# A graph kernel's edge stage: GpSimd gates the gathered rows in four products and two sums instead of one product and one sum

## The diff under test

The product over [128, 4, 3, 128] becomes four over [128, 3, 128], one for each gathered set of rows. The sum over [128, 4, 128] becomes two over [128, 2, 128], each of which waits for the products of its two sets. The counts that the semaphores are waited for follow.

```diff
                 def gate(u, s):
                     pool.wait_ge(u_in[s], (u - s) * 32 + 64)
                     pool.sem_inc(pool_hop, 1)
-                    c = u_hc[s][:, :, 0:U].rearrange("p k (t d) -> p k t d", t=3)
-                    g.tensor_tensor(c, c, u_hc[s][:, :, MULT:MULT + 3].unsqueeze(3).to_broadcast([P, 4, 3, P]),
-                                    ALU.mult).then_inc(u_scaled, 1)
-                    pool.wait_ge(u_scaled, u + 1)
-                    pool.sem_inc(pool_hop, 1)
-                    g.tensor_tensor(u_hc[s][:, :, P:D], u_hc[s][:, :, P:D], u_hc[s][:, :, D:U], ALU.add)\
-                        .then_inc(u_gated, 1)
+                    for k in range(4):
+                        c = u_hc[s][:, k, 0:U].rearrange("p (t d) -> p t d", t=3)
+                        g.tensor_tensor(c, c, u_hc[s][:, k, MULT:MULT + 3].unsqueeze(2).to_broadcast([P, 3, P]),
+                                        ALU.mult).then_inc(u_scaled, 1)
+                    for h in range(2):
+                        pool.wait_ge(u_scaled, u * 4 + (2 * h + 2))
+                        pool.sem_inc(pool_hop, 1)
+                        sl = slice(2 * h, 2 * h + 2)
+                        g.tensor_tensor(u_hc[s][:, sl, P:D], u_hc[s][:, sl, P:D], u_hc[s][:, sl, D:U], ALU.add)\
+                            .then_inc(u_gated, 1)
...
                 def stat(u, s):
-                    dve.wait_ge(u_gated, u + 1)
+                    dve.wait_ge(u_gated, u * 2 + 2)
```

## What the kernel has to compute

```python
gate = sigmoid(gate_weight * delta_agg + gate_bias)[:, None]
layer0 = (1.0 - gate) * h_mean + gate * concatenate([h_ego, h_neighbor], axis=1)
x = layernorm(x + layer0)
# per head, with row = src and col = dst of every edge
feats = maximum(x @ w1 + bb1, 0.0) @ w2 + bb2
x_cat = concatenate([feats[row], feats[col], elem[:, None]], axis=1)
e1 = leaky_relu((maximum(x_cat @ a1 + aab1, 0.0) @ a2 + aab2)[:, 0])
w = exp(e1 - max(e1))
h = segment_sum(w[:, None] * feats[col], row) / (segment_sum(w, row) + 1e-10)[:, None]
x = layernorm(x + h)
```

## The kernel as it stood

| | before |
|---|---|
| time, median of three runs | 3913.26 us (3912.49 to 3913.71) |
| profiled execution: time / span | 3918.82 us / 3917.1 us |
| busy over the span: TensorE matmul | 3210.5 us (82%) |
| VectorE | 3020.7 us (77%) |
| ScalarE | 1858.0 us (47%) |
| GpSimd | 1941.9 us (50%) |
| steady edge stage, 1500 to 3380 us, of 1880 us: TensorE matmul | 1712.88 us, granted clock 1.00 |
| VectorE / ScalarE / GpSimd there | 1648.36 / 804.76 / 749.75 us |

### Its profile

One profiled execution on the slowest core, in us unless ns is written; L12 is line 12 of the kernel. 1 busy time (PEld: TensorE's weight loads), 2 busy tenths in 40 slices (PEclk: granted clock), 3 DMA queues, 4 the chain that ended last, 5 costly groups with the idle time before them and its releaser, 6 DMA issues. The chain is left out here.

```text
span 3917.1 us, 67467 instructions
## 1 busy us (share of the span) xinstructions
PE 3210.5 (82%) x15697; PEld 2162.5 (55%) x15697; DVE 3020.7 (77%) x9152; ACT 1858.0 (47%) x4352; POOL 1941.9 (50%) x2027
## 2 busy tenths in 40 slices
PE   5998878859888858999999999999999999945554
PEld 3555546535555536666666666666666666722222
DVE  5998868754333347888888888888888888868887
ACT  3666657645555544444444444444444444424443
POOL 0027656667777744433344433344433344228887
PEclk9999989979999979999999999999999999965555
DMA  6887878735555553333333333333333333126664
GB/s 195 313 306 255 275 235 287 239 117 191 175 177 177 177 188 113 107 104 97 104 102 107 107 101 98 104 104 107 107 100 98 104 104 107 59 75 180 180 177 134
DMA packets 290688, 596.12 MB, mean 152 GB/s; under 512 B 43006, under 2 KB 200490, under 8 KB 290630
## 3 DMA queue, kind: packets, MB, share of 16 engines
q1 hardware_dynamic: 214518, 362.52, 28.5%
q0 software_dynamic: 75744, 232.45, 18.4%
q10 hardware_dynamic: 368, 0.52, 0.0%
HBM read 287.39 MB, written 322.05 MB: 156 GB/s over the span
## 5 line engine op out<-in xcount | busy, mean ns | idle before, releaser
L985 PE MATMUL bank<-w_node,xT 128*128 128x384 f32 x1564 | 591.0, 502 | 39.5 <-ACT bank L588 38.3
L1388 PE MATMUL bank<-xh,w1h 128*128 128x512 f32 x1568 | 541.4, 426 | 72.5 <-DVE hidT L1299 61.1
L1218 ACT ACTIVATE hidT<-bank,b1c 128x512 f32<-128x512 f32 x392 | 267.6, 683 | 512.7 <-PE bank L1388 512.7
L1151 POOL COPY u_idx<-idx_s 128x8 int32 (+1 forms) x98 | 18.4, 188 | 968.9 <-issue 476.6
L1388 PE MATMUL bank<-xh,w1l 128*128 128x512 f32 x1568 | 494.6, 396 | 0.0
L1388 PE MATMUL bank<-xl,w1h 128*128 128x512 f32 x1568 | 492.0, 395 | 0.0
L1299 DVE TENSOR_SCALAR hidT<-bank,b1c 128x512 f32<-128x512 f32 x392 | 293.1, 748 | 136.4 <-PE bank L1388 136.1
L1733 PE MATMUL bank<-agg,pick 128*128 128x256 f32 x392 | 214.2, 675 | 220.5 <-ACT pick L1570 133.7
L985 PEld LDWEIGHTS bank<-w_node,xT 128*128 128x128 f32 x1564 | 288.3, 197 | 186.6 <-ACT bank L588 42.8
L1402 PE MATMUL bank<-hidT,w2f 128*64 128x256 f32 x3136 | 383.4, 386 | 8.2 <-issue 8.2
L1206 ACT ACTIVATE u_x<-u_h,u_nb,u_r 128x256 f32<-128x256 f32 x392 | 203.6, 590 | 357.9 <-DVE u_nb L1294 189.5
(11 more groups left out here) (243 smaller groups left out, 7129.5 us busy)
## 6 DMA issues: line engine op xcount, KB each, us to landing
hc_tab<-H SPq DMA_DIRECT2D x78, 960.0 KB
hc_tab<-zero_row SPq DMA_DIRECT2D x26, 2880.0 KB
er<-edge_tab SPq DMA_DIRECT2D x196, 256.0 KB, 2.9
X<-in_x SPq DMA_DIRECT2D x78, 640.0 KB
out_x<-O SPq DMA_DIRECT2D x78, 640.0 KB
edge_tab<-u_x SPq DMA_DIRECT2D x98, 256.0 KB, 2.2
edge_tab<-feat SPq DMA_DIRECT2D x98, 256.0 KB, 2.2
u_hc<-hc_tab,u_idx POOLq DMA_INDIRECT x392, 4.4
```

Of the source, the lines that this page charges most:

```text
L985: ins = t_.matmul(p[:, 0:384], xT[i % XR][:, c * P:(c + 1) * P], w_node[:, c, :], start=False, stop=c == 1, skip_group_check=True)
L1218: a.activation(hidT[m][:, :], bank[2 + m % 2][:, :], ACT.Relu, bias=b1c[:, m:m + 1])\
L1388: ins = t_.matmul(bank[2 + m % 2][:, :], w[:, c, m * P:(m + 1) * P], xx[s][:, c, :], start=n == 0, stop=n == 5)
```

## Measured

Slower: a run takes 1.2% more time than it did.

The changed kernel takes 3962.93 us (3961.09 to 3964.96, six runs) against 3913.63 us beside it (3912.49 to 3915.58, six runs): a ratio of 1.0125, 95% interval 1.0112 to 1.0138. The change makes the kernel slower by 49 us, where 173 us less was forecast. The profiled execution's span grows from 3917.1 to 3960.7 us, by 43.6 us; the profiled execution of the kernel before ran 5 us longer than the median of its timed runs.

A forecast was written before the change was run, and what follows sets the result against it. The prediction took TensorE, working with gaps, to set the edge stage's pace; 1.8 us saved per unit times 96 units gave 173 us less, so 3740 us, range 3685 to 3870 (faster 0.78, same 0.05, slower 0.17).

The forecast's parts named there:

- the place: Edge stage: TensorE's gaps come from VectorE's small u_nb, 3.039 us in the median, which stands still until GpSimd's product is over.
- both gaps of TensorE: Edge stage: TensorE idle 0.69 us for hidT on VectorE, and 1.18 us before L1412 through ScalarE's delayed u_x.
- the prediction's 2.2: Cost of TensorE's two edge-stage gaps per unit in us, with matmul ends taken as modelled about 0.15 us late.
- If VectorE gets in after the first piece: Edge stage: u_nb then ends about 1.9 us earlier, hidT is in time, some 0.3 us of the second gap stays.
- the rest of the sum: Edge stage: hidT in time and some 0.3 us of the second gap left; 1.8 us per unit times 96 units, 173 us.
- the right rival: GpSimd keeps the upper hand through four pieces: u_nb waits 3.6 us in place of 2.8, 3990 us; slower 0.17.
- The slack of VectorE: Other VectorE products may meet a piece and lose part of it; VectorE has slack for most of that.

## Afterwards

### Why the prediction was wrong

**The main cause.** A small VectorE product, the offset u_nb of the layer norm, stands still while GpSimd's gating products run, and TensorE waits behind it, first for the relu hidT that follows u_nb on VectorE. Cut in four, the products still run as one unbroken stretch, which is longer (3.17 us in place of 2.78), and u_nb waits for the whole of it: 3.50 us in the median in place of 3.04, or 0.46 us more. Over 92 or so units that is 42 us. TensorE's idle time before the matmuls that wait for hidT grows by 42.3 us, from 72.5 to 114.8, and the profiled span by 43.6 us. The kernel went from 3913.63 to 3962.93 us; what makes up the last few of these 49 us was not traced. With the sum alone cut in two it took 3915.53 us, so the loss is the four products'.

**What was right: the place.** The prediction read that u_nb, held by GpSimd's product, makes both gaps of TensorE. With u_nb made by ScalarE in place of VectorE and the four products left as they are, the kernel took 3795.45 us, which shows both that u_nb's wait is what costs and that the cut products don't by themselves. With each product made to wait for the one before, TensorE's idle time before the two groups of matmuls fell from 72.5 to 15.0 us and from 102.6 to 26.5 us, so both gaps hung on u_nb. In one unit of the trace before, where a late DMA issue kept the two apart, u_nb took 0.17 us and TensorE had no gap. For the cost of the two gaps the prediction put about 0.15 us on each, by which a matmul's record ends late. In the trace of before, just ahead of the first gap, each row of two matmuls lasts 0.62 to 0.63 us and the next starts 0.46 or 0.47 us after it, so a record ends some 0.16 us after the next matmul has started:

```profile
2410.48 0.62 PE L1388 MATMUL bank<-xh,w1h 128*128 128x512 f32 x2
2410.94 0.63 PE L1388 MATMUL bank<-xh,w1l 128*128 128x512 f32 x2
2411.41 0.63 PE L1388 MATMUL bank<-xl,w1h 128*128 128x512 f32 x2
2411.87 1.04 PE L1376 MATMUL bank<-ident,u_x 128*128 128x128 f32 x8
```

With 0.16 us more for each of the two gaps, an estimate from these rows, they come to 0.69 + 1.18 + 0.32 = 2.19 us per unit, the prediction's 2.2.

**The step that failed: "If VectorE gets in after the first piece".** The prediction counted on a turn for VectorE between two pieces, and named no row for it. There was none. In the timeline of the changed kernel u_nb starts at 2410.53 and ends at 2414.03, 0.09 us after the fourth product and not after the first. Another VectorE instruction, ajunk, which met the products in a unit whose gather was issued late, was held for 3.15 us, also through all four. The prediction had taken the number of pieces for the number of turns. In the edge stage the trace before showed VectorE let in only where GpSimd was idle, for 0.18 us between its product and its sum, which depends on it. A row of GpSimd products without a break stands in its last stage, and there VectorE did get turns (shown below, at what stays open).

**What the runs showed in its place.** Four products in a row hold VectorE to their end as one product does (u_nb 3.50 us in the median, against 3.04), and a real wait of each for the one before lets it in. With such waits, which leave GpSimd idle for 0.18 us after each piece, u_nb fell to 1.20 us in the median and the kernel to 3751.25 us (0.9586 of before, interval 0.957 to 0.9602), near the 3740 us forecast: 163 us won where the sum had 173, so the rest of the sum was about right. With only a semaphore increment between the products it took 3963.48 us, and with a wait that was already met 3961.0 us: both leave the four products in one stretch, and u_nb at 3.50 us.

**The other side.** The prediction named the right rival, four pieces in a row that keep VectorE out, with 3990 us; it gave it too small a chance. Its size was off by one term: a piece was put at 0.9 us and the stretch at 3.6, and it measured 3.17, as the pieces overlap a little (0.83 us each, 0.78 us apart).

**The slack of VectorE.** That the other VectorE products would meet pieces and could bear it was right. With the waits between the products ajunk took up to 0.94 us in place of 0.29, and TensorE's wait for hidT on VectorE was down to 2.6 us in the whole run.

**Where u_nb is let go.** In the steady unit of the kernel before it ends 0.02 us after GpSimd's single product, at 2412.88 against 2412.86, though by the records u_nb started first (2409.79 against 2410.08). In that of the changed kernel it also started first (2410.53 against 2410.77); the first piece ended at 2411.60, the fourth at 2413.94, and u_nb at 2414.03.

**What stays open.** Why these four products give VectorE no turn. Idle time in the records is not needed everywhere. In the last stage of the kernel before, GpSimd runs eight products of 128x256 in a row, none of which waits for the one before, and VectorE's sums get in after five of them, one by one: z, for one, takes 0.83 us there in place of 0.42, and ends 0.28 us after a product, while the next one is running.

```profile
3499.17 5.51 POOL L1529 TENSOR_TENSOR val<-er,wgt 128x256 f32<-128x256 f32 x8 [23.11 <-issue]
```

```profile
3501.07 0.79 POOL L1529 TENSOR_TENSOR val<-er,wgt 128x256 f32<-128x256 f32 x1
```

```profile
3501.31 0.83 DVE L1658 TENSOR_TENSOR z<-agg,er 128x256 f32<-128x256 f32 x1
...
3506.28 0.42 DVE L1658 TENSOR_TENSOR z<-agg,er 128x256 f32<-128x256 f32 x1
```

In the changed kernel VectorE, where it stood waiting, was let in between two of the four products in none of 281 cases, between the fourth product and the first sum in 93 of 94, though the records show no idle time there either, and between the two sums in 1 of 4; with u_nb on ScalarE it was let in between the two sums in 91 of 94. Whether the length of the products, their form, or the waits that stand between them makes the difference was not tried; nor an idle time without a dependency, nor how short one would do.

### What to carry to other kernels

Where a short VectorE instruction waits for a long GpSimd one, cutting the long one was only half of the work here: look in the trace whether the short one ends after the first piece. Four pieces in a row held it here for their whole length, while another row of GpSimd products in the same kernel did not. The cut alone cost 49 us, and the same cut with each piece waiting for the one before won 163 us (3914.68 - 3751.25). Taking the waiting instruction off VectorE's list won 119 us, without a break between the pieces.

### What the runs showed of the hardware that was not expected

- Four GpSimd products of 384 elements, one behind the other, held a VectorE product of four elements for 3.50 us in the median, where one product of 1536 held it for 3.04 us. Increments or met waits between them changed nothing (3.50 us both); a wait of each piece for the one before, with 0.18 us of idle time, brought it to 1.20 us.
- Not every row of GpSimd products does that: between eight products of 256 elements in the last stage, without idle time in the records, VectorE's sums got in five times (z 0.83 us in place of 0.42), and most of the products took 0.79 us in place of 0.61.
- The cut itself is cheap: four products take 3.17 us where one took 2.78, and two sums 1.41 us where one took 1.28.
- u_nb is held although its record starts before GpSimd's: 2410.53 against 2410.77 in the changed kernel, where 0.17 us would have been enough for it. Whether what holds it begins ahead of the product's record, or that record starts late, the trace doesn't tell.
